# Query products of five head groups from f16 halves, with the weights split on ScalarE and GpSimd

**Profile.** The page is one execution under the profiler, slowest core; times in us unless marked ns, Lnnn a source line. Parts: engine busy times, 40 slices in busy tenths (PEclk is TensorE's granted clock), DMA queues, the critical chain, the costliest instruction groups (busy, mean ns, idle before and its releaser), DMA issues.

```text
span 205.3 us, 3915 instructions; the slowest of 8 cores (202.5 to 205.3 us)
## 1 busy us (share of the span) xinstructions
PE 190.9 (93%) x1573; PEld 153.4 (75%) x1573; DVE 132.9 (65%) x291; ACT 111.0 (54%) x224; POOL 37.3 (18%) x45
## 2 busy tenths in 40 slices
PE   8899997999899999899969898999999999998994
PEld 8698794886678674676849687878868877677984
DVE  2237379369658969797758843669887986907503
ACT  2012355464266638589456652378695786472910
POOL 0105004000324336046486131000000000001000
PEclk9999999999999999999999999999999999999999
DMA  4899999999999999999999997989936205110001
GB/s 96 204 384 309 335 329 328 338 349 343 340 349 338 336 344 325 314 284 211 318 316 347 341 342 273 271 244 329 321 137 209 49 11 193 22 26 0 3 0 46
DMA packets 10278, 49.56 MB, mean 241 GB/s; under 512 B 1284, under 2 KB 1892, under 8 KB 6292
## 3 DMA queue, kind: packets, MB, share of 16 engines
q1 hardware_dynamic: 10260, 49.31, 75.0%
HBM read 49.08 MB, written 0.23 MB: 240 GB/s over the span
## 4 chain that ended last, share of the span: by engine, by line
issue 33%; PE 32%; DVE 15%; DMA 12%; ACT 2%; POOL 2%; SPq 1%; POOLq 0%; DVEq 0%
DMA wq<-in_wq 12%; PE ps L462 6%; DVE roped L1174 5%; PE ps L863 3%; PE ps L505 3%; PE ps L608 3%; PE ps L851 3%; DVE probT L1127 2%; DVE stat L1195 2%; PE ps L647 2%; DVE mxn L1160 2%; PE ps L521 1%; PE ps L489 1%; PE ps L554 1%; DVE prob L1167 1%
## 5 line engine op out<-in xcount | busy, mean ns | idle before, releaser
L661 PE MATMUL ps<-wo,lat 128*112 128x384 f32 (+2 forms) x104 | 31.3, 432 | 0.2 <-ACT lat L886 0.2
L462 PE MATMUL ps<-xnT,wq 128*128 128x112 f32 x224 | 29.5, 281 | 0.5 <-DMA wq<-in_wq 0.3
L462 PEld LDWEIGHTS ps<-xnT,wq 128*128 128x128 f32 x224 | 28.2, 196 | 1.6 <-DMA wq<-in_wq 1.0
L879 ACT ACTIVATE prob<-ps,mxn 112x375 f32<-112x375 f32 x32 | 18.3, 572 | 18.5 <-DVE mxn L1160 18.4
L1160 DVE TENSOR_REDUCE mxn<-ps 112x1 f32<-112x375 f32 x32 | 17.3, 545 | 12.2 <-PE ps L608 11.7
L744 PE MATMUL ps<-ones 128*128 128x128 f32 x148 | 21.4, 303 | 1.3 <-POOL half_neg L1441 1.0
L661 PEld LDWEIGHTS ps<-wo,lat 128*112 128x112 f32 x104 | 15.9, 177 | 8.4 <-issue 2.2
L1455 POOL TENSOR_SCALAR ffn<-ffn 128x1024 bf16<-128x1024 int32 x16 | 17.1, 1078 | 27.2 <-ACT ffn L943 25.1
L744 PEld LDWEIGHTS ps<-ones 128*128 128x128 f32 x148 | 19.9, 216 | 1.8 <-POOL half_neg L1441 1.0
L608 PE MATMUL ps<-kvT,qd 128*112 128x375 f16 x96 | 21.0, 328 | 0.3
L1127 DVE SCALAR_TENSOR_TENSOR ffn<-ffn 128x512 f16<-128x512 f32 x32 | 20.2, 685 | 0.4
(11 more groups left out here) (151 smaller groups left out, 301.6 us busy)
## 6 DMA issues: line engine op xcount, KB each, us to landing
ffn<-in_ffn SPq DMA_DIRECT2D x16, 1024.0 KB, 19.5
wo<-in_wo SPq DMA_DIRECT2D x8, 1024.0 KB, 16.0
wq<-in_wq SPq DMA_DIRECT2D x7, 1024.0 KB, 13.6
kcq<-in_kcq SPq DMA_DIRECT2D x7, 768.0 KB, 17.1
qrkr<-in_qrkr SPq DMA_DIRECT2D x4, 640.0 KB, 21.5
kckv<-in_kckv SPq DMA_DIRECT2D x8, 256.0 KB, 16.3
qrkr<-in_qrkr SPq DMA_DIRECT2D x4, 512.0 KB, 11.6
wq<-in_wq SPq DMA_DIRECT2D x4, 256.0 KB, 8.4
```

Source lines behind the costliest of these rows:

```text
L462: last = nc.tensor.matmul(ps[:, qh_bank(G, h), h * S:(h + 1) * S], wq[:, G % 2, h, c], xnT[:, c], start=(c == 0), stop=(c == DK - 1))
L661: last = nc.tensor.matmul(ps[0:S, bank, cols], lat[:, G % 2, h], wo[:, G % 2, h, cols], start=(first and h == 0), stop=(final and h == HG ...
L879: nc.scalar.activation(prob[0:S, h, :], ps[0:S, SC[h % 2], 0:L], ACT.Exp, bias=mxn[0:S, h:h + 1], accum_out=rsum[0:S, h:h + 1]).then_inc(e ...
```

**Starting point.**

- three timed runs: 207.24, 209.69, 230.05 us (median 209.69)
- the profiled execution: 207.51 us, span 205.3 us on its slowest core
- spans of the eight cores: 202.5 to 205.3 us
- busy of the span: TensorE, VectorE, ScalarE, GpSimd: 93%, 65%, 54%, 18%
- TensorE busy, 151 to 164 us (a step of the second layer): 13.00 of 13.00 us
- GpSimd busy, 125 to 177 us: 0
- GpSimd: scaling 112x512 f32, rounding 128x512 f32 to f16, subtraction 128x512: 0.695, 0.609, 1.156 us
- DMA share, 41 to 73 us / 125 to 138 / 151 to 164 us: 1.00 / 0.87 / 0.37
- ScalarE idle ahead of the third step's first rounding pass and first exponential (57 to 61 us): 1.07 and 0.62 us
- last normalise of a second-layer step ends / TensorE starts its turns: 147.47 / 147.59 us

**Task.**

```python
def xattn0(hidden_q, kv_c, Wq, w_kc_q, w_kc_kv, W_qr, W_kr, Wo):
    q_hk = (hidden_q @ Wq.T).reshape(B, S, H, K)
    q_big = apply_rope(einsum('bshk,hkq->bshq', q_hk, w_kc_q))   # first layer only
    kv_r = apply_rope(kv_c)
    q_r = einsum('bshq,hqr->bhsr', q_big, W_qr)
    k_r = einsum('bld,hdr->bhlr', kv_r, W_kr)
    attn = softmax(einsum('bhsr,bhlr->bhsl', q_r, k_r))
    ctx_c = einsum('bhsl,bld->bhsd', attn, kv_r)
    ctx_lat = einsum('bhsd,hkd->bshk', ctx_c, w_kc_kv)
    return ctx_lat.reshape(B, S, H * K) @ Wo.T
# xattn1 is the same without the rope of q_big
x = x + tanh(g_xattn[0]) * xattn0(layernorm(x), ctx, ...)
x = x + tanh(g_ffn[0]) * ffn0(layernorm(x), ...)   # ternary weights, int8 activations, gelu
x = x + tanh(g_xattn[1]) * xattn1(layernorm(x), ctx, ...)
x = x + tanh(g_ffn[1]) * ffn1(layernorm(x), ...)   # f16 activations, f32 weights, gelu
```

**Change tried.** In five of the eight groups (G = 2, 3, 5, 6, 7) the query product takes f16 halves of the weights and of the normed input: 48 f16 products for a group in place of 16 f32 ones. The first layer's weights (G = 2 and 3) are scaled and rounded to the high half by ScalarE, two passes of 512 columns a head, and GpSimd subtracts to make the low half; the second layer's (G = 5, 6, 7) are scaled, rounded and subtracted by GpSimd, three passes a head. The halves replace the f32 weights in the same buffer. GpSimd also splits the first layer's normed input; in the second layer the f16 halves that the folded group uses anyway serve, and two ScalarE copies of the f32 input go. Other work of ScalarE (the absolute sums and rounding passes of the feed-forward weights) moves to other places in its order, the take of the queries comes later in G = 1, and two weight loads come earlier in the queue.

```diff
@@ -53,6 +53,7 @@
 FOLD_SCALE = 16.0
 FOLDED = GROUPS
+HALVED = GROUPS + 1
 EPS = 1e-5
...
@@ -251,6 +255,10 @@
             return QHB2 if G == GROUPS + 1 or G == 0 and h >= HG // 2 else QHB
+
+        def halved(G):
+
+            return G in (GROUPS - 2, GROUPS - 1) or G >= HALVED
@@ -370,8 +378,8 @@
             load_qrkr(2)
             load_kckv(1)
+            load_wq(3)
             load_ffn(0, 4, 5)
-            load_wq(3)
             load_kcq(3)
@@ -412,10 +420,10 @@
             load_wq(6)
             load_ffn(1, 3, 4)
+            load_wq(7)
             load_ffn(1, 7, 8)
             load_ffn(1, 4, 6)
             load_kckv(6)
-            load_wq(7)
             load_wo(6)
@@ -448,7 +456,22 @@
             def qh(G, heads):
-                for h in heads:
+                for h in heads if halved(G) else ():
+                    if G < GROUPS:
+                        pe.wait_ge(wq0_parted, HG * (G - GROUPS + 2) + h + 1)
+                    else:
+                        pe.wait_ge(wq_parted, HG * (G - HALVED) + h + 1)
+                    if G == GROUPS - 2 and h == 0:
+                        pe.wait_ge(xn16_made, 1)
+                    if G == HALVED and h == 0:
+                        pe.wait_ge(xn_low, 2)
+                    for i, k in THREE:
+                        for c in range(DK):
+                            last = nc.tensor.matmul(ps[:, qh_bank(G, h), h * S:(h + 1) * S],
+                                                    wq16[:, G % 2, h, i, c], xn16[:, k, c],
+                                                    start=(i + k == 0 and c == 0),
+                                                    stop=(i == 1 and c == DK - 1))
+                for h in heads if not halved(G) else ():
                     if G == 0:
@@ -457,8 +480,6 @@
                         if h == 0 and G == 0:
                             normed(0, c)
-                        if h == 0 and G == FOLDED + 1 and c == 0:
-                            pe.wait_ge(xn_copied, 2)
                         last = nc.tensor.matmul(ps[:, qh_bank(G, h), h * S:(h + 1) * S], wq[:, G % 2, h, c],
@@ -680,7 +701,7 @@
                 last_of_0 = G == GROUPS - 1
-                gap0, gap1, gap3 = (((1,), (2, 3), ()), ((1,), (2, 3), ()), ((0, 1), (2, 3), ()),
+                gap0, gap1, gap3 = (((1,), (2, 3), ()), ((1,), (2,), ()), ((0, 1), (2, 3), ()),
                                     ((), (), ()), ((1,), (2,), (3,)), ((0,), (1,), (2, 3)),
@@ -692,13 +713,15 @@
                     out_(G - 1, (1,))
                 scores(G, 2)
-                if queries and before and ly == 0:
+                if G == 1:
+                    qh(n, (3,))
+                if G == 2:
                     qb(n, 0)
...
                 scores(G, 3)
                 if queries and ly == 0:
-                    for j in range(1 if before else 0, QK):
+                    for j in range(1 if G == 2 else 0, QK):
                         qb(n, j)
@@ -880,16 +903,18 @@
                                      accum_out=rsum[0:S, h:h + 1]).then_inc(exp_done, 1)
-            def take(done, count, dst, bank, signal, cols=N):
+            def take(done, count, dst, bank, signal, cols=N, scale=1.0):
                 act.wait_ge(done, count)
-                nc.scalar.activation(dst, ps[:, bank, 0:cols], ACT.Copy).then_inc(signal, 1)
+                nc.scalar.activation(dst, ps[:, bank, 0:cols], ACT.Copy,
+                                     scale=scale).then_inc(signal, 1)
...
             def take_qh(G):
-                take(qh_done, qh_count(G), flat(qhk[:, :, :]), qh_bank(G), qh_out)
+                take(qh_done, qh_count(G), flat(qhk[:, :, :]), qh_bank(G), qh_out,
+                     scale=1.0 / W_SCALE if halved(G) else 1.0)
@@ -952,7 +977,7 @@
                                      scale=W_SCALE).then_inc(f1_high, 1)
-            def step(G, extra=((),) * 5):
+            def step(G, extra=((),) * 6):
@@ -965,10 +990,12 @@
                 more(0)
                 exp(G, 1)
-                if queries and ly == 0:
+                if G in (0, 2):
                     take_qh(n)
                 more(1)
                 exp(G, 2)
+                if G == 1:
+                    take_qh(n)
                 exp(G, 3)
@@ -983,7 +1010,7 @@
                 nc.scalar.activation(flat(ctxT[:, :, :]), ps[:, PVB, 0:N], ACT.Copy,
                                      scale=1.0 / P_SCALE).then_inc(pv_out, 1)
-                if last_of_0:
+                if ly == 0:
                     more(5)
@@ -998,6 +1025,19 @@
                 if ly == 0:
                     more(4)
+
+            def halve_wq(k):
+
+                G, h = GROUPS - 2 + k // HG, k % HG
+                if h == 0:
+                    act.wait_ge(wq_in[G % 2], 16 * ((G + G % 2) // 2))
+                if k >= 3:
+                    act.wait_ge(wq0_parted, k - 2)
+                nc.scalar.activation(fold32[:, k % 3], wq[:, G % 2, h].rearrange("p c k -> p (c k)"),
+                                     ACT.Copy, scale=W_SCALE).then_inc(wq0_scaled, 1)
+                act.wait_ge(wq0_scaled, k + 1)
+                nc.scalar.activation(wq16[:, G % 2, h, 0].rearrange("p c k -> p (c k)"),
+                                     fold32[:, k % 3], ACT.Copy).then_inc(wq0_high, 1)
@@ -1022,10 +1062,12 @@
             take_qr(0)
             take_qd(0)
-            step(0, [[], [(kv_high, False)], [], [(absolute, 0)], [(absolute, 2)]])
-            step(1, [[(absolute, 4)], [], [], [(absolute, 6)], [(round_, 0)]])
-            step(2, [[(round_, 1)], [(round_, 2)], [], [(round_, 3)],
-                     [(round_, 4), (round_, 5), (round_, 6)]])
+            step(0, [[], [(kv_high, False)], [], [(halve_wq, 0)], [(halve_wq, 2)],
+                     [(halve_wq, 1)]])
+            step(1, [[(halve_wq, 3)], [(absolute, 0)], [(absolute, 2)], [(absolute, 4)],
+                     [(halve_wq, 4), (halve_wq, 5), (round_, 0)], [(absolute, 6)]])
+            step(2, [[(halve_wq, 6), (halve_wq, 7)], [(round_, 1), (round_, 2)], [], [(round_, 3)],
+                     [(round_, 4), (round_, 5), (round_, 6)], []])
             step(3, [[], [], [(absolute, 14)], [(round_, 7)], [(round_, 9), (round_, 10), (round_, 11)],
@@ -1076,12 +1118,6 @@
             nc.scalar.activation(xn16[:, 0, 0:2].rearrange("p c s -> p (c s)"),
                                  ps[:, NORMB[0], 0:2 * S], ACT.Copy).then_inc(xn_high, 1)
-            act.wait_ge(xn_high2, 1)
-            nc.scalar.activation(xnT[:, 2:4].rearrange("p c s -> p (c s)"),
-                                 ps[:, NORMB[1], 0:2 * S], ACT.Copy).then_inc(xn_copied, 1)
-            act.wait_ge(xn_low, 1)
-            nc.scalar.activation(xnT[:, 0:2].rearrange("p c s -> p (c s)"),
-                                 ps[:, NORMB[0], 0:2 * S], ACT.Copy).then_inc(xn_copied, 1)
             take_qd(GROUPS)
@@ -1387,9 +1423,7 @@
                                   ps[:, NORMB[1], 0:2 * S]).then_inc(xn_high2, 1)
             for i in range(2):
-                dve.wait_ge((xn_high, xn_copied)[i], 1)
-                if i == 1:
-                    dve.wait_ge(xn_high2, 1)
+                dve.wait_ge((xn_high, xn_high2)[i], 1)
                 low_half(xn16[:, 1, 2 * i:2 * i + 2].rearrange("p c s -> p (c s)"),
@@ -1437,10 +1471,34 @@
                                         fold32[:, k], high, ALU.subtract).then_inc(fold_parted, 1)
+            def part_wq(G, h):
+
+                k = HG * (G - HALVED) + h
+                scaled, head = fold32[:, k % 3], wq[:, G % 2, h].rearrange("p c k -> p (c k)")
+                high, low = [wq16[:, G % 2, h, i].rearrange("p c k -> p (c k)") for i in range(2)]
+                if h == 0:
+                    pool.wait_ge(wq_in[G % 2], 16 * ((G + G % 2) // 2))
+                if k < 3:
+                    pool.wait_ge(fold_parted, 3)
+                else:
+                    pool.wait_ge(wq_parted, k - 2)
+                nc.gpsimd.tensor_scalar(scaled, head, W_SCALE, 1.0, ALU.mult,
+                                        ALU.mult).then_inc(wq_scaled, 1)
+                pool.wait_ge(wq_scaled, k + 1)
+                nc.gpsimd.tensor_copy(high, scaled).then_inc(wq_high, 1)
+                pool.wait_ge(wq_high, k + 1)
+                nc.gpsimd.tensor_tensor(low, scaled, high, ALU.subtract).then_inc(wq_parted, 1)
+
             nc.gpsimd.memset(ones[:, :], 1.0).then_inc(const_made, 1)
...
             pool.wait_ge(const_made, 2)
             rstd(0)
+            pool.wait_ge(n_out, 1)
+            pool.wait_ge(n_out2, 1)
+            nc.gpsimd.tensor_copy(xn16[:, 0], xnT[:, :, :]).then_inc(xn16_high, 1)
+            pool.wait_ge(xn16_high, 1)
+            nc.gpsimd.tensor_tensor(xn16[:, 1], xnT[:, :, :], xn16[:, 0],
+                                    ALU.subtract).then_inc(xn16_made, 1)
             rope_sums(0, slice(0, N // 2), rope_mul0, rope_add0)
@@ -1455,8 +1513,20 @@
```

(26 more changed lines are left out.)

**After the run.** New time over old: 1.0343, so slower.

The change makes the kernel slower: 215.73 us (median of 4 runs, 215.39 to 218.52) for 209.07 us before (median of 4, 207.24 to 230.05). In some executions, and in those profiled on the two chips of the later runs, the cores of one die were granted a lower TensorE clock than the others, so the ratio, 1.0343 (95% interval 1.0244 to 1.0443), is that of the fast executions alone, and the later runs are compared by the cores of the other die. The profiled execution took 215.58 us, its span is 213.5 us on core 6.

A forecast was written before the change was run, and what follows sets the result against it. It took TensorE as almost full in both attention layers, with softmax on VectorE and ScalarE ending the same steps. From about 208.5 us, -1.2 +1.0 +1.2 gave 209.5 us, range 206.0 to 213.5.

The forecast's parts named there:

- shorter products: Query products of five groups: f16 takes 0.9 us less TensorE time each; 0.3 us a step seen, 1.2 us gained in all.
- what stays of a late third step: First layer: of 2.8 us lateness, waits at the fold use up part, so about 1 us stays.
- GpSimd against VectorE: Second layer: two normalises on each step's chain meet GpSimd passes, up to 0.8 us a step, about 1.2 us over three.
- GpSimd keeps up, barely: Second layer: GpSimd's three splitting passes take about 2.5 us a head; it is busy nearly throughout but keeps up.
- the way to slower that the prediction named: Fold's wait covers nothing and GpSimd delivers the seventh group's heads late, holding its turns: 214.5 us; slower had chance 0.20.
- The late third step: First layer: ScalarE's splitting passes, 4.6 us around the third step's first exponential, make last heads and later exponentials 2.8 us late.
- What comes back at the fold: Fold: its weights land 15.6 us after issue, set by full DMA queues; a late third step uses up this wait.
- The wait of ScalarE's squares behind VectorE's sums: At the fold: ScalarE stands 2.2 us behind VectorE sums queued behind it; a late third step uses this up.

**Why the prediction was wrong.**

It forecast 209.5 us, no change beyond 2%, in the range 206.0 to 213.5; the kernel took 215.73 us, 6.7 us more than the 209.07 us of before. The sum was -1.2 us (shorter products), +1.0 us (what stays of a late third step), +1.2 us (GpSimd against VectorE). **The main cause of the slowdown is that the 36 splitting passes GpSimd makes in the second layer collide with VectorE's low-half passes over the second feed-forward network's weights.** Three of those take 3.25 to 3.60 us instead of 1.90 on the slowest core, and in VectorE's order of work the queries' low half and the next step's maxima stand behind them. With the same GpSimd passes put into a scratch tile that nothing reads, on the kernel before, the three steps in which GpSimd splits (the fifth to the seventh) still took 44.7 to 45.4 us for 40.1, on cores whose clock stayed full. The second loss, 2.9 us, is the third step; 0.7 us of it came back at the fold.

- *GpSimd against VectorE (the step that failed).* The prediction had the right pair of engines but priced the wrong instruction: it took a normalise that had met a GpSimd pass (0.82 us for 0.42), counted two on each step's chain, and came to 1.2 us. Normalise passes did lengthen, by 1.5 us over the whole kernel on the slowest core, but the low-half passes lengthened by 5.9 us, and they stand ahead of the scores. For them the sum had no term, and the prediction gave no reason for leaving them out. The term was 1.2 us; GpSimd's passes alone cost the three steps 4.6 to 5.3 us in the scratch kernel, and with the shorter products the steps lost 4.7 us net. With 14 of these passes cut to 64 columns and everything else of the change kept, the steps took 39.2 to 40.1 us instead of 44.4 to 45.7, although the normalise passes stayed long (483 ns on average). Before the change these passes fitted into steps in which TensorE was full; what they would take beside a busy GpSimd was not asked. The profile's page listed them as one group: 32 passes, 20.2 us.

  The Trainium skill, "SBUF — State Buffer", section "Who interferes with whom", says that a VectorE instruction with two SBUF inputs contends with a GpSimd instruction that reads SBUF, and that one with at most one SBUF input outside the two-port modes does not. The traces here agree: the pass with two SBUF inputs went from 685 to 869 ns on average over all 32, the same instruction with one input in PSUM stayed at 617 ns beside the same GpSimd passes.

- *GpSimd keeps up, barely (held).* In the changed kernel no query product of the second layer waited for a half, on any of the eight cores (in its repetition on another chip one core waited once, 0.5 us): GpSimd's three passes took 2.5 us a head where VectorE left them alone and 3.7 us in the collision (1.05, 0.94 and 1.59 us with their waits), in steps that had themselves become longer. With VectorE's low-half passes cut to 64 columns, which made the steps short again, such waits of 0.2 to 1.3 us appeared on four of the eight cores. So the way to slower that the prediction named, late halves and nothing back at the fold, 214.5 us, is near the measured time but is not what happened.

- *Shorter query products (held in the second layer, not in the first).* 0.3 us in each of four steps was forecast. With GpSimd's second-layer passes cut to a quarter of their width, steps 5 to 7 took 39.2 to 39.8 us for 40.1 on the four cores of the better die (the one with the higher granted clock), 0.3 to 0.9 us less, where 0.9 was forecast. The second step, the one of the four in the first layer, took 0.1 us more.

- *The late third step (held).* Eight ScalarE passes around its first exponential were to make it 2.8 us late (the 4.6 us that they add, less the 1.7 us that ScalarE idled, would be 2.9); it was 2.6 us (21.57 for 19.00 us) on five of the eight cores. The passes took 0.61 to 0.63 us for the 0.58 assumed, and no run separates them from GpSimd's subtraction behind them. On the other three cores it was 3.3 to 3.5 us: their TensorE was granted 0.92 of full speed over the step. On core 2 it was busy for 2.42 of the 4.00 us from 62 to 66 us, waiting for halves (granted 0.86 there), and from 66 to 68 us it ran at the lower level, 1.2 for 2.4 GHz. The same waits on the slowest core brought no fall, so what decides it is not shown.

- *What comes back at the fold (sign held, size not).* Of the 2.8 us, 1.8 was to come back because the fold had waited for its weights, as TensorE did before on its slowest core:

```profile
107.26 2.05 PE L566 MATMUL ps<-v_sb,wq 128*128 128x128 f32 x16 [1.57 <-DMA wq<-in_wq]
```

  The stretch from the fourth step's first score to the fifth's went from between 48.78 and 50.60 us to 48.63 or 48.64 us on every core: the wait is gone, but the stretch had been 2.0 us too long only on that core and 0.7 us on average. So 2.2 us of the late third step stayed, for the 1.0 of the sum. On another chip, with the first layer's change alone, the median core of the better die was 3.3 us longer; whether anything came back there can't be told, as the granted clock in that stretch averaged 0.94 on that die in every kernel traced there.

The wait of ScalarE's squares behind VectorE's sums, which the prediction also expected a late third step to use up, shrank (core 6; it was 1.25 us on this core before, 2.2 on core 3):

```profile
113.16 0.69 ACT L1088 ACTIVATE ps<-roped,stat 112x512 f32<-112x512 f32 x1 [0.41 <-DVE stat L1383]
```

The two losses account for the whole to within 0.7 us: the second layer's change alone cost 4.9 us and the first layer's alone 3.3 us on the same die of one chip, 8.2 us in all, and both together 7.5 us on another.

**What to carry to other kernels.**

Before work is given to an idle GpSimd, list every VectorE pass that will run beside it and mark those that read two tiles in SBUF: each of those has to be priced again (here 0.63 us became 1.1 to 1.2 us in a run of three), and so has whatever waits behind them in VectorE's order, whether or not it touches the new work. A pass of the same form that takes one input from PSUM went at its old price, so in this kernel where the data lies decided as much as which engine was free. And where a gain on the busiest engine rests on a chain of three engines (here ScalarE, GpSimd, TensorE), read first what the chain delays: here 0.3 to 0.9 us was gained in three steps where the splitting was short, and 2.6 us was lost in the one step whose exponentials stood behind it.

**What was not expected of the hardware.**

The collision costs both sides: GpSimd's passes beside VectorE's triples went from 1.16, 0.62 and 0.61 us to between 1.47 and 1.59, 1.05, and 0.94 us, and one rounding that met two low-half passes took 1.81 us. It also holds small passes: with 14 low-half passes cut to 64 columns, three of them took 1.82 us together beside GpSimd, where one took 0.21 us by itself, as VectorE's timeline shows (core 5):

```profile
138.87 1.82 DVE L1163 SCALAR_TENSOR_TENSOR ffn<-ffn 128x64 f16<-128x64 f32 x3
...
141.22 0.21 DVE L1163 SCALAR_TENSOR_TENSOR ffn<-ffn 128x64 f16<-128x64 f32 x1
```

and GpSimd's at the same time:

```profile
138.74 1.16 POOL L1491 TENSOR_TENSOR wq<-fold,wq 128x512 f16<-128x512 f32 x1
139.87 0.62 POOL L1486 TENSOR_SCALAR fold<-wq 128x512 f32<-128x512 f32 x1
```

Taken one by one, the first of the three ran from 138.87 to 139.98 us and the second from 139.90 to 140.56: each ended 0.07 to 0.08 us after the GpSimd pass that it had found running (139.90 and 140.49). The third began before GpSimd's next pass and took 0.21 us. So in these rows a pass of VectorE that comes second waits until the GpSimd pass ends, and what it pays goes by the rest of that pass and not by its own size.
